# A graph kernel that sorts edges by scatter: four units ahead of the flag, zeros in other portions, x later, and an early scatter

**Profile.** The page is one execution under the profiler, slowest core; times in us unless marked ns, Lnnn a source line. Parts: engine busy times, 40 slices in busy tenths (PEclk is TensorE's granted clock), DMA queues, the critical chain, the costliest instruction groups (busy, mean ns, idle before and its releaser), DMA issues.

```text
span 908.9 us, 19755 instructions
## 1 busy us (share of the span) xinstructions
PE 823.0 (91%) x5447; PEld 618.6 (68%) x5447; DVE 529.5 (58%) x2141; ACT 474.9 (52%) x1903; POOL 426.6 (47%) x431
## 2 busy tenths in 40 slices
PE   5676699999989999888898979998999999999997
PEld 3235488899878988778787868985555556555554
DVE  7988789999879978777777867855000004000002
ACT  1102799999979979777777867862010002000001
POOL 1777767777777777777777777300000000000000
PEclk9855699999989999998888988998999999999999
DMA  8699757476656676655556554465888886888872
GB/s 317 175 358 357 227 154 210 146 197 200 170 160 190 190 184 172 190 175 165 166 165 170 181 152 155 157 217 192 310 305 294 311 310 213 302 311 301 302 262 71
DMA packets 158781, 199.65 MB, mean 220 GB/s; under 512 B 118270, under 2 KB 125357, under 8 KB 152274
## 3 DMA queue, kind: packets, MB, share of 16 engines
q1 hardware_dynamic: 129032, 138.31, 48.2%
q10 hardware_dynamic: 16330, 45.80, 13.7%
q0 software_dynamic: 13312, 14.48, 5.3%
HBM read 118.83 MB, written 78.68 MB: 217 GB/s over the span
## 4 chain that ended last, share of the span: by engine, by line
PE 39%; POOL 24%; issue 15%; DMA 11%; DVE 8%; SPq 3%; POOLq 0%; ACT 0%; DVEq 0%; ACTq 0%
PE acc L986 29%; POOL records L520 24%; DMA records<-stage 6%; DMA stage<-metaX 5%; PE acc L915 1%; PE acc L876 1%; PE acc L792 1%; PE acc L858 1%; DVE arena L1124 1%; PE acc L793 1%; PE acc L920 1%; SPq L358 1%; DVE arena L1063 1%; DVE z_sb L1378 1%; DVE stats L1141 1%
## 5 line engine op out<-in xcount | busy, mean ns | idle before, releaser
L520 POOL DMA_INDIRECT records<-stage x416 | 422.3, 1015 | 149.7 <-issue 119.9
L915 PE MATMUL acc<-ohw,ohd 128*128 128x128 f32 (+1 forms) x1300 | 278.2, 297 | 0.0
L986 PE MATMUL acc<-arena,ohd 128*128 128x447 f32 (+1 forms) x700 | 265.4, 541 | 3.8 <-DVE x_sb L1357 3.8
L676 ACT ACTIVATE arena<-acc 128x256 f32<-128x256 f32 (+1 forms) x625 | 239.4, 383 | 54.2 <-PE acc L920 40.2
L1235 DVE TENSOR_SCALAR ohd<-iotaD,rec 128x128 f32<-128x128 f32 x650 | 203.0, 312 | 82.8 <-PE acc L920 45.0
L920 PE MATMUL acc<-rec,ohs 128*128 128x66 f32 x1300 | 229.6, 260 | 0.0
L986 PEld LDWEIGHTS acc<-arena,ohd 128*128 128x128 f32 x700 | 133.5, 191 | 134.6 <-issue 134.4
L915 PEld LDWEIGHTS acc<-ohw,ohd 128*128 128x128 f32 x1300 | 209.5, 201 | 0.0
L920 PEld LDWEIGHTS acc<-rec,ohs 128*128 128x128 f32 x1300 | 208.0, 202 | 0.3
L630 ACT ACTIVATE ohw<-ohs,rec 128x128 f32<-128x128 f32 x450 | 182.6, 406 | 27.3 <-DVE ohs L1236 27.1
L1236 DVE TENSOR_SCALAR ohs<-iotaF,rec 128x128 f32<-128x128 f32 x650 | 194.8, 300 | 0.3
(11 more groups left out here) (179 smaller groups left out, 448.3 us busy)
## 6 DMA issues: line engine op xcount, KB each, us to landing
arena<-wmat SPq DMA_DIRECT2D x50, 1562.5 KB, 7.1
wmat<-arena ACTq DMA_DIRECT2D x72, 390.5 KB
rec<-records SPq DMA_DIRECT2D x25, 680.0 KB, 4.8
records<-rec SPq DMA_DIRECT2D x19, 884.0 KB, 6.7
stage<-in_edge_attr_dram SPq DMA_DIRECT2D x103, 128.0 KB
wmat<-arena ACTq DMA_DIRECT2D x24, 391.0 KB
records<-stage POOLq DMA_INDIRECT x416
records<-rec ACTq DMA_DIRECT2D x6, 884.0 KB, 8.9
```

Source lines behind the costliest of these rows:

```text
L520: pool.indirect_dma_start(out=records[:, :], out_offset=bass.IndirectOffsetOnAxis(ap=stage[0:n, k, c, REC:ROW].bitcast(I32), axis=0), in_= ...
L676: act.activation(rows[:, par, :, at:at + n], work[j % 2][:, 0:2 * P].rearrange("p (m n) -> p m n", m=2)[:, :, 0:n], ACT.Copy)
L915: pe.matmul(b[:, P:P + n], ohd[:, s, :], ohw[:, s, P - n:P], start=True, stop=(j < TC - 1), skip_group_check=True)
L986: mm = pe.matmul(acc[:, to:to + n], hslot[:, k, :], wslot[:, k, at:at + n], start=first, stop=False, skip_group_check=True)
```

**Timings so far.**

- three runs: 908.82, 909.81, 914.73 us
- profiled execution: 910.87 us, span 908.9 us, mean granted clock 0.926
- busy, share of the span: PE 91%, PEld 68%, DVE 58%, ACT 52%, POOL 47%
- chain that ended last, by engine: PE 39%, POOL 24%, issue 15%, DMA 11%, DVE 8%
- chain that ended last, by line: PE acc L986 29%, POOL records L520 24%, DMA records<-stage 6%, DMA stage<-metaX 5%
- scatters, L520: 416 times, 422.3 us busy, mean 1,015 ns

**Computes.**

```python
h = max(layernorm(x), 0)
hl = h @ W_lin + b_lin
msg = hl[dst] + (edge_attr_64 @ W_edge + b_edge)
x = x + relu(segment_sum(msg, src))

def gcn(h, W, b):            # row = src + loops, col = dst + loops, w = edge_weight + ones
    deg = segment_sum(w, row)
    dinv = where(deg > 0, rsqrt(deg), 0)
    return segment_sum((dinv[row] * w * dinv[col])[:, None] * (h @ W)[col], row) + b

h = max(layernorm(x), 0)
x = x + gcn(relu(gcn(h, W1, b1)), W2, b2)
```

**Patch.** Four units instead of three are scattered ahead of the flag. The 25 zero tiles, which were 6 stored by ACT and 19 by SyncE (two behind each refill), become 5 by ACT at the start, 16 by SyncE (one behind each of the 16 refills ahead of the flag), and 4 by ACT, one inside each of the first four tile builds, from the `zeros` tile. The units that may run before all zeros are in go from 8 to 10. The load of `x` is issued only after the first record rows are ready. GpSimd scatters 128 rows of zeros into `table` (not read on the sorted path) before its first unit, and waits for it. `record_rows` still splits after the first 64 of 416 columns, since `EARLY` is 4 units before and after.

```diff
--- before.py
+++ after.py
@@ -159,6 +159,8 @@
         list_pads = sem("list_pads")
         zeros_set = sem("zeros_set")
         first_meta = sem("first_meta")
+        warm_rows = sem("warm_rows")
+        warm_done = sem("warm_done")
         pads_set = sem("pads_set")
         pos_ready = sem("pos_ready")
         meta_kept = sem("meta_kept")
@@ -174,6 +176,7 @@
         spread_set = sem("spread_set")
         zeros_first = sem("zeros_first")
         zeros_mid = sem("zeros_mid")
+        zeros_late = sem("zeros_late")
         zeros_rest = sem("zeros_rest")
         rec_zero = sem("rec_zero")
         bias_sum = sem("bias_sum")
@@ -252,16 +255,18 @@
         pool_turn = sem("pool_turn")
 
         HALF = C // 2
-        FIRST = 3
-        EARLY = (FIRST + 1) * UNIT
+        FIRST = 4
+        EARLY = FIRST * UNIT
         PARTS = ((0, EARLY), (EARLY, C))
-        ZFIRST, ZMID, MIDDLE = 6, 15, 8
+        ZFIRST, ZMID, ZLATE, MIDDLE = 5, 13, 21, 10
         G = 5
         PAIRS = [(c, min(C, c + 5 * G)) for c in range(0, C, 5 * G)]
         PIECE = 5
         WEIGHED = range(2, TC, 3)
         BY_ACT = TC - len(WEIGHED)
         STORES = 4
+        ZERO_AT = 13
+        assert T == ZLATE + NREC
         LOADS = ((0, 6), (6, TC))
         EDGE_ADDS = (4, 8, 12, 16, 20)
         FROM = 3
@@ -330,11 +335,17 @@
             eng.dma_start(records[t * P * TC:(t + 1) * P * TC, :].rearrange("(p j) r -> p j r", p=P),
                           rec[:, NREC - 1, :, :]).then_inc(done, 16)
 
+        def zero_more(eng, t):
+
+            at = records[t * P * TC:(t + 1) * P * TC, :].rearrange("(p j) r -> p (j r)", p=P)
+            eng.dma_start(at.rearrange("p (a r) -> p a r", a=4),
+                          zeros[:, 0:TC * REC // 4].unsqueeze(1).broadcast_to([P, 4, TC * REC // 4])).then_inc(zeros_rest, 16)
+
         def all_zeroed(eng):
 
             eng.wait_ge(zeros_first, 16 * ZFIRST)
             eng.wait_ge(zeros_mid, 16 * (ZMID - ZFIRST))
-            eng.wait_ge(zeros_rest, 16 * (T - ZMID))
+            eng.wait_ge(zeros_late, 16 * (ZLATE - ZMID))
 
         @block.sync
         def _(sp):
@@ -367,13 +378,15 @@
             sp.wait_ge(pos_ready, 1)
             zeroed = ZFIRST
             for n in range(FIRST):
+                if n == FIRST - 1:
+                    sp.wait_ge(pos_ready, 2)
                 for k in range(NSTG):
                     sp.wait_ge(scattered[k], (n + 1) * 16 * STG)
                     stage_edges(n + 1, k)
                     stage_meta(n + 1, k)
-                    for t in range(zeroed, min(T, zeroed + 2)):
-                        zero_tile(sp, t, zeros_mid if t < ZMID else zeros_rest)
-                    zeroed = min(T, zeroed + 2)
+                    zero_tile(sp, zeroed, zeros_mid if zeroed < ZMID else zeros_late)
+                    zeroed += 1
+            assert zeroed == ZLATE
 
             sp.wait_ge(pos_ready, 2)
             fast = sorted_fits(sp)
@@ -522,6 +535,14 @@
                         ap=stage[0:n, k, c, REC:ROW].bitcast(I32), axis=0),
                     in_=stage[0:n, k, c, 0:REC], in_offset=None).then_inc(scattered[k], 16)
 
+            pool.iota(slotI[:, 0, :], [[0, 1]], base=0, channel_multiplier=1).then_inc(warm_rows, 1)
+            pool.wait_ge(zeros_set, 1)
+            pool.wait_ge(warm_rows, 1)
+            pool.indirect_dma_start(
+                out=table[:, :], out_offset=bass.IndirectOffsetOnAxis(ap=slotI[:, 0, :], axis=0),
+                in_=zeros[:, 0:D], in_offset=None).then_inc(warm_done, 16)
+            pool.wait_ge(warm_done, 16)
+
             pool.wait_ge(zeros_first, 16 * ZFIRST)
             pool.wait_ge(first_meta, 1)
             for n in range(FIRST):
@@ -543,7 +564,8 @@
 
                 pool.wait_ge(zeros_mid, 16 * (ZMID - ZFIRST))
                 scatter_units(FIRST, MIDDLE)
-                pool.wait_ge(zeros_rest, 16 * (T - ZMID))
+                pool.wait_ge(zeros_late, 16 * (ZLATE - ZMID))
+                pool.wait_ge(zeros_rest, 16 * (T - ZLATE))
                 scatter_units(MIDDLE, UNITS - 1)
                 for k in range(NSTG):
                     pool.wait_ge(stage_in[k], UNITS * 32 - 16 + (16 if k == NSTG - 1 else 0))
@@ -572,8 +594,9 @@
             act.wait_ge(rec_zero, 1)
             for t in range(ZFIRST):
                 zero_tile(act, t, zeros_first)
+            act.wait_ge(pads_set, 2)
+            act.wait_ge(first_meta, 1)
             act.dma_start(x_sb[:, 1:T, :], x[NR:N, :].rearrange("(t p) f -> p t f", p=P)).then_inc(x_in, 16)
-            act.wait_ge(pads_set, 2)
             act.dma_start(x_sb[OFF:P, 0, :], x[0:NR, :]).then_inc(x_in, 16)
             act.dma_start(wl[:, :], W_lin).then_inc(weights_in, 16)
             act.dma_start(w1[:, :], W1).then_inc(weights_in, 16)
@@ -657,6 +680,8 @@
 
                             act.wait_ge(row_summed, t + 1)
                             act.wait_ge(edge_added, t + 1)
+                        if isinstance(q, int) and q == 0 and j == ZERO_AT:
+                            zero_more(act, ZLATE + m)
                         if j % 4 == 3 and j // 4 < STORES and not first:
                             store_row(*before_, j // 4)
                         if j == TC - 1:
```

**Estimate beforehand.** GpSimd's chain of 416 indirect scatters was taken to set the time. 3.4 + 1.1 + 1 - 1.5, about 4 us off 909.8, led to a predicted 905.5 us, range 901.5 to 910.

**After the run.** Slower: a run takes 1.2% more time than it did.

The changed kernel took 919.9, 921.45 and 924.5 us, a median of 921.45. A fourth execution took 4268.15 us; what disturbed it is open, the ratio leaves it out, and with it the median is 922.98 us. The kernel before took 910.66 us in the median of 908.82, 909.81, 911.52 and 914.73. The ratio to the kernel before is 1.0116, 95% interval 1.0083 to 1.0149: slower by about 1.2%.

The account below looks back on a forecast made before the run.

Parts of the forecast that it names:

- 3.4 (first scatter): GpSimd's first scatter took 4,406 ns against a median of 959; an early scatter of zeros while GpSimd idles saves 3.4 us.
- 1.1 (earlier start): Start of GpSimd's scatter chain: with x out of the way and one zero tile fewer, about 24.7 us, saving 1.1 us.
- 1 (less traffic): Zero-tile stores beside GpSimd's scatters: fewer of them may give 1 us more.
- 1.5 (a later refill): Next stage-buffer refill, now behind four tile loads: about 1 to 2 us of additional GpSimd wait, 1.5 in the sum.
- The builds start some 12 us later, and that fits into the slack.: First record loads move from 102.1 to about 115 us; the delay, some 12 us, fits into 31.9 us of TensorE idle.
- If GpSimd stood still for some 10 us, the time would be about 914.: Strongest way to the other side: GpSimd stands some 10 us behind the four tile loads, giving about 914 us.

**Why the prediction was wrong.**

It forecast a gain of about 4 us, to 905.5, from 3.4 (first scatter) + 1.1 (earlier start) + 1 (less traffic) less 1.5 (a later refill); off 909.8 that sum gives 905.8. The kernel became slower by about 11 to 12 us.

The main cause is that the first refill of a stage buffer after the flag came too late, and GpSimd, whose scatters set the end, stood idle for it. The wait was 10.6 us in one profile of the changed kernel and 13.7 us in another, against 2.5 before. Put right by that alone, with a refill behind each of the first four loads, in straight code, the kernel took 910.04 us, as fast as the kernel before (ratio 0.9987, 0.9973 to 1.0002). Four units ahead of the flag as the only change to the kernel before cost 7.0 us, with a wait of 9.2.

- **"One tile more costs about 1 to 2 us of additional wait."** This is the step that failed. It counted one more load (the four took 9.5 us, three had taken 6.8) and didn't ask where the return of SyncE's loop over the tiles to its head would fall. With three units ahead, the fourth tile of the first pass brought four refills with it, and the return (8.3 us from the last refill's issue to the next) came when the buffers had just been filled. With four units, the pass has no refill: four loads, then the return with 5.2 us of nothing, then register reads, and 10.4 us after the last load the first refill. With the first eight tiles in straight code, and the same order of loads and refills, it needed 2.4 us there, the wait was 3.3 us, and the kernel took 913.19 us. The Trainium skill says, on its page "Runtime: NRT & Kernel Launch", section "Instruction fetch mechanics", that a taken branch to code outside the window that is held forces a fetch before execution goes on. The trace agrees so far: the queue of instructions moved two packets in the 5.2 us, and straight code had no such hole. That the fetch takes all of the 5.2 us no run here shows.
- **"The first scatter's 4.4 us are a cost of first use, which an early scatter takes away."** Not borne out. With four units ahead of the flag as the only change, and no early scatter, the first scatter took 1.15 us. The long one appears in the one profile of the kernel before; what made it stays open. Against that profile the 3.4 us were there (the second scatter began 3.5 us earlier, the 65th 5.1 us), but they were not kept: the last 256 scatters took 4.3 us longer. In the seven profiles other than this one they took 257.6 to 259.7 us, against 255.4 in the kernel before, also where the zero tiles were stored as before, and what made them longer is open too. A single long record beside 415 short ones was taken for a rule.
- **"With `x` later the chain starts 1.1 us earlier."** It started at 25.8 us as before (25.4 in a second profile). GpSimd now waited for DVE's first record rows, written from 24.7 us on, and the first scatter ran about a microsecond after them. The transfers had been only just the last to come.
- **"Fewer zero tiles beside the scatters give 1 us."** Not seen: the 415 scatters behind the first took 423.0 us, against 417.9 before. With the zero tiles stored as before and the rest of the change in place the kernel took 919.36 us, against 922.64 for the changed kernel beside it. So the regrouping probably cost some 3 us, mostly in the same wait, as SyncE reached its loads 2.6 us later; the two sets of times touch, so this is likely and not shown.
- **"The builds start some 12 us later, and that fits into the slack."** Right in what it meant for the end: they began 16.3 us later (121.9 against 105.6), and the stretch from the last scatter to the end stayed at 331.6 us, against 332.9. The 31.9 us that were read as slack are waits of TensorE for ACT's `edge_buf`, not for records; that these can take up a delay was argued from them and not shown.
- **"If GpSimd stood still for some 10 us, the time would be about 914."** This is what happened: the right mechanism, and the right size of the wait. The time came out higher because of the gains set against it one wasn't there (the earlier start) and another was lost again in the later scatters.

In all eight profiles the span ended 331.6 to 333.7 us after the start of the last scatter (576.0 and 908.9 before, 575.0 and 908.3 with the refills between the loads, 582.3 and 915.2 with four units alone, 588.4 and 920.9 in the second profile of the changed kernel). So what the scatters lost was lost at the end.

**What to carry to other kernels.**

When a change lets more work through ahead of a branch, go along the issuing engine's code from there to its next refill, with loads, register reads and loop returns, and hold it against the time that the full buffers last (here sixteen scatters, 20 us). Don't put the refill that feeds the engine that sets the end behind loads that have slack: with a refill behind each load the loss was gone. Before one long record goes into a sum as a first-use cost, look for it in a second execution.

**What the runs showed that was not expected.**

The return of SyncE's loop over tiles costs far more than its instructions. From the end of the last load to the next refill it took 10.4 and 12.9 us in two profiles of the changed kernel, with holes of 5.2 and 5.9 us at the loop's head, and 2.4 us in straight code. The first hole, 127.9 to 133.2 us in the changed kernel, has two packets of the queue that brings instructions (DMA queues in this stretch: packets, MB, share):

```profile
q14 instruction: 2, 0.02, 1.2%
```

It is so at every return. In the eight traces together SyncE went back to the loop's head 28 times; 2.4 to 5.9 us passed each time before its next instruction, and each of these holes has one to three such packets. The eight times that the loop was left instead, the next instruction came within 0.05 us, and no packet began. So instructions were loaded in every hole. The changed kernel's whole span has 94 such packets in 917 us. In straight code one packet moved in the 2.4 us from the last load to the refill, and left no hole. So the holes come with the way back and not with any packet. One of these packets takes 0.3 to 0.7 us, so what the rest of a hole is spent on isn't shown, and the profile doesn't say for which engine a packet was.
